# One stream of units for each of three attentions, with the next pair's preparation between the units, and ScalarE's short copy directly behind its exp

**Trace summary.** One profiled execution on the slowest core, in us unless ns is written; L12 is line 12 of the kernel. 1 busy time (PEld: TensorE's weight loads), 2 busy tenths in 40 slices (PEclk: granted clock), 3 DMA queues, 4 the chain that ended last, 5 costly groups with the idle time before them and its releaser, 6 DMA issues.

```text
span 1790.7 us, 25936 instructions
## 1 busy us (share of the span) xinstructions
PE 1496.2 (84%) x8925; PEld 1083.2 (60%) x8925; DVE 1062.5 (59%) x2273; ACT 728.9 (41%) x1214; POOL 103.0 (6%) x129
## 2 busy tenths in 40 slices
PE   6999999777779876787779999999988888888446
PEld 5665666555544443665566778787847484847345
DVE  3434434688777655778778161616167777775434
ACT  2312121456555654545442122222228474757122
POOL 0000000000000000001000000000000000000233
PEclk9999999888889997989989999999999899989579
DMA  9340000400000000000029500000000000000077
GB/s 322 104 141 0 0 0 0 158 12 11 11 0 1 1 1 12 12 3 8 11 98 342 163 1 2 1 2 2 31 6 2 6 0 5 0 5 0 22 250 232
DMA packets 56607, 88.58 MB, mean 49 GB/s; under 512 B 10419, under 2 KB 48428, under 8 KB 56366
## 3 DMA queue, kind: packets, MB, share of 16 engines
q1 hardware_dynamic: 54142, 72.08, 12.7%
q10 hardware_dynamic: 512, 11.11, 1.8%
q0 software_dynamic: 1872, 4.27, 0.6%
HBM read 65.74 MB, written 38.35 MB: 58 GB/s over the span
## 4 chain that ended last, share of the span: by engine, by line
issue 44%; PE 33%; DVE 9%; ACT 4%; DVEq 4%; DMA 2%; POOL 1%; ACTq 1%; SPq 1%; POOLq 0%
PE bank L1757 6%; PE bank L1758 6%; PE bank L1820 3%; PE bank L1577 3%; DVE plo L823 3%; PE bank L1597 2%; PE bank L1579 2%; DMA jx<-copy_routed 2%; PE bank L1531 2%; PE bank L1689 1%; ACT hq L1324 1%; ACTq L1323 1%; ACT phi L1265 1%; PE bank L1714 1%; DVEq L1018 1%
## 5 line engine op out<-in xcount | busy, mean ns | idle before, releaser
L823 DVE TENSOR_TENSOR plo<-e,phi 120x512 f16<-120x512 f32 x256 | 185.5, 741 | 85.7 <-ACT phi L1265 80.0
L1597 PE MATMUL bank<-Q,Kpad 128*120 128x256 f16 x1024 | 209.3, 287 | 8.6 <-ACT MBT L1257 8.6
L1271 ACT ACTIVATE e<-bank 120x512 f32<-120x512 f32 x256 | 152.7, 597 | 67.6 <-PE bank L1602 37.4
L778 DVE TENSOR_REDUCE MB<-bank 128x4 bf16<-128x480 f32 x256 | 149.9, 650 | 17.9 <-PE bank L1579 11.8
L1265 ACT ACTIVATE phi<-e 120x512 f16<-120x512 f32 x256 | 158.1, 623 | 0.0
L1577 PE MATMUL bank<-Kpad,Q 128*128 128x480 f16 x256 | 108.5, 424 | 56.3 <-issue 32.5
L1601 PE MATMUL bank<-MBT,selm 128*120 128x256 bf16 x512 | 143.8, 281 | 0.0
L1602 PE MATMUL bank<-MBT,sels 128*120 128x256 bf16 x512 | 143.8, 281 | 0.0
L1620 PE MATMUL bank<-V,phi 120*128 120x34 f16 (+1 forms) x1024 | 85.4, 176 | 56.1 <-DVE plo L823 55.0
L1597 PEld LDWEIGHTS bank<-Q,Kpad 128*120 128x120 f16 x1024 | 117.3, 138 | 10.7 <-ACT MBT L1257 10.7
L1495 PE MATMUL bank<-xT,winT 128*127 128x512 f32 (+1 forms) x256 | 114.8, 594 | 4.7 <-ACTq L1185 4.7
(11 more groups left out here) (270 smaller groups left out, 2907.8 us busy)
## 6 DMA issues: line engine op xcount, KB each, us to landing
copy_routed<-zeros SPq DMA_DIRECT2D x1, 17028.0 KB
jw<-copy_experts SPq DMA_DIRECT2D x23, 641.0 KB, 4.8
h1w<-copy_h1T SPq DMA_DIRECT2D x1, 4096.0 KB, 18.9
h2w<-copy_h2T SPq DMA_DIRECT2D x1, 4096.0 KB, 14.1
ctxp<-in_ctxT SPq DMA_DIRECT2D x13, 240.0 KB, 2.6
jx<-copy_routed SPq DMA_DIRECT2D x23, 132.0 KB, 4.9
m<-in_mask SPq DMA_DIRECT2D x9, 240.0 KB, 2.7
copy_experts<-in_w1e SPq DMA_DIRECT2D x2, 1024.0 KB
```

Source lines behind the costliest of these rows:

```text
L778: dve.tensor_reduce(MB[:, t, h0 // 8, SK + h0 % 8:SK + h0 % 8 + 4], bank[2 + n % 4][:, 0:4 * SK].rearrange("p (h k) -> p h k", h=4), AX.X, ...
L823: dve.tensor_tensor(plo[:, u % 3, :], e32[:, u % 3, :], phi[:, u % 3, :], ALU.subtract).then_inc(s.lo, 1)
L1271: act.activation(e32[:, u % 3, :], bank[2 + u % 4][0:SK, :], ACT.Exp).then_inc(s.exp, 1)
L1597: pe.matmul(ps, Kpad[:, v, r, g, b * SK:b * SK + SK], Q2[:, g, qs], start=(v == 0), stop=False)
```

**Timings so far.**

| what | value |
|---|---|
| median of three runs | 1794.96 us |
| profiled execution, its own time | 1792.7 us |
| span of the profile | 1790.7 us |
| PE busy | 1496.2 us (84%) |
| VectorE (DVE) busy | 1062.5 us (59%) |
| ScalarE (ACT) busy | 728.9 us (41%) |
| mean granted TensorE clock | 0.928 |
| maxima of the approximate scores, DVE | 149.9 us, 256 of 650 ns |
| low parts `plo`, DVE | 185.5 us, 256 of 741 ns |
| exponentials / short copies, ACT | 152.7 / 158.1 us, 256 each of 597 / 623 ns |

**Computes.**

```python
# layer 1 (16 heads; queries = layernorm(x), keys = values = ctx)
e = jnp.einsum('nqhd,nkhd->nhqk', q, k) / jnp.sqrt(jnp.float32(EMBED))
e = jnp.where(mask == 0, jnp.float32(-1e+20), e)
attn = jax.nn.softmax(e, axis=-1)
out = jnp.einsum('nhqk,nkhd->nqhd', attn, v)
...
# layer 2 (16 heads)
score = jnp.einsum('bhqd,bhkd->bhqk', _q, _k) * inv
score = score + mask.astype(score.dtype) * -1000000000.0
attn = jax.nn.softmax(score, axis=-1)
ctx = jnp.einsum('bhqk,bhkd->bhqd', attn, _v)
return ctx @ wo + bo
...
# layer 3 (32 heads): as layer 2, with scores = jnp.where(mask, NEG, scores)
```

**Change tried.** The hardware loops over the pairs are replaced by one unrolled list of steps for each attention, the same on all engines. A step has a unit of the present pair and a share of the work of its neighbours: the projection, splitting, maxima and transposes for the next pair, the keys and values of the one after it (late in the pair), and the transposes and the output projection of the one before (early in the pair). The steps of the pair number -1 hold the preparation of the first pair alone. Tiles that two pairs now share in time (`Kpad`, `Q2`, `MBT`, `V2`) are there twice, even and odd. The eight PSUM banks are dealt out anew: three for scores (four before), two for values (four), two for the approximate scores of the next pair (four; the first pair's keep four), one for transposes and the output projection. ScalarE makes `phi` of a unit directly behind that unit's `e32`, where before the exponential of the next unit stood between the two; VectorE makes a unit's `plo` two steps behind its scores. For layer 3 the padded low keys are made in eight single steps. The sums of values are read out eight times a pair, not four.

The diff, cut to its core (buffers, semaphores and the helpers for keys, queries and values are left out):

```diff
+        self.first, self.last = (3, 11) if heads == 16 else (3, 27)
+        self.turned = (5, 6) if heads == 16 else (6, 8)
+        self.projected = (7, 8) if heads == 16 else (10, 12)
+        self.flipped = (9, 10, 11, 13) if heads == 16 else (14, 18, 23, 29)
+        self.keyed, self.valued, self.columned = heads - 3, heads - 2, heads - 1
+        self.lows = (4, 5, 6, 7) if heads == 16 else (4, 6, 8, 10, 12, 14, 16, 18)
+        self.split, self.stated, self.normed = (5, 10, 12) if heads == 16 else (5, 20, 23)
+        self.checked = 12
         self.c0 = self.u0 = self.a0 = 0
+    def tiles(self, u):
+        return min(max(-(-self.approx * (u - self.first + 1) // (self.last - self.first + 1)), 0), self.approx)
...
-    V2 = put("V2", [SK, 2 * 16 * 2 * 17 + 1024], F16, at)
+    V2 = [put(f"V2_{n}", [SK, 2 * 32 * 2 * 9], F16, at) for n in ("even", "odd")]
...
+    Kpad3_even = put("Kpad3_even", [128, 2, 8, 4, 2 * SK], F16, at)
+    at = [kpad_at]
+    Kpad12 = [put(f"Kpad12_{n}", [128, 2, 4, 4, 2 * SK], F16, at) for n in ("even", "odd")]
+    at = [r3]
+    Kpad3_odd = put("Kpad3_odd", [128, 2, 8, 4, 2 * SK], F16, at)
+    Kpad = {"l1x": Kpad12, "l2x": Kpad12, "l3x": [Kpad3_even, Kpad3_odd]}
...
+    Q2 = {"l1x": [Q2_even, Q2_odd1], "l2x": [Q2_even, Q2_odd2], "l3x": [Q2_even, Q2_odd2]}
+    MBT = {"l1x": [MBT_even, MBT_odd1], "l2x": [MBT_even, MBT_odd2], "l3x": [MBT_even, MBT_odd2]}
...
@@ VectorE @@
+            def split_keys(j):
+                dve.wait_ge(s.k32, L.c0 + j + 1)
                 dve.tensor_copy(khi[:], k32[:])
                 dve.drain()
+                if j >= 1:
+                    dve.wait_ge(s.klow, L.c0 + j)
                 dve.tensor_tensor(klo[:], k32[:], khi[:], ALU.subtract)
+            def padded_keys(j, part):
+                if j >= 2 and part == 0:
+                    dve.wait_ge(s.sc, L.u0 + (j - 1) * n)
+                for r in range(part * HG // 2, (part + 1) * HG // 2):
+                    last = dve.tensor_scalar(K[j % 2][:, 0, r, :, :], khi[:], rm[:, r:r + 1], None, ALU.mult)
+                if part == 1:
+                    dve.drain().then_inc(s.kpad, 1)
...
+            def maxima(j, m):
+                t, h0 = m // hq, 4 * (m % hq)
+                dve.wait_ge(s.ap, L.a0 + j * L.approx + m + 1)
+                b = bank[(5, 6, 2, 3)[m % 4] if j == 0 else 5 + m % 2]
+                dve.tensor_reduce(MB[:, t, h0 // 8, SK + h0 % 8:SK + h0 % 8 + 4],
+                                  b[:, 0:4 * SK].rearrange("p (h k) -> p h k", h=4), AX.X, ALU.max).then_inc(s.red, 1)
...
+            def low_part(g):
+                dve.wait_ge(s.phi, L.u0 + g + 1)
+                dve.tensor_tensor(plo[:, g % 3, :], e32[:, g % 3, :], phi[:, g % 3, :], ALU.subtract).then_inc(s.lo, 1)
...
+            def projected(i, h):
+                if h == 0:
+                    dve.wait_ge(s.bo, L.c0 + i + 1)
+                dve.wait_ge(s.out, 2 * (L.c0 + i) + h + 1)
+                residual(i, h, bank[7][:, :]).then_inc(s.half if h == 0 else res_done, 1)
+            mask(0)
+            value_rows(0)
+            for step in range(-n, PAIRS * n + L.projected[1] + 1):
+                i, u = step // n, step % n
+                ahead, after, before = 0 <= i + 1 < PAIRS, 0 <= i + 2 < PAIRS, 0 <= i - 1 < PAIRS
+                if 0 <= step - 2 < PAIRS * n:
+                    low_part(step - 2)
+                sg, rest = (step - 3) // (n // 8) - 1, (step - 3) % (n // 8)
+                if rest == 0 and 0 <= sg < 8 * PAIRS:
+                    consume(sg)
+                sg, rest = (step - 4) // (n // 8) - 1, (step - 4) % (n // 8)
+                if rest == 0 and sg % 2 and 0 <= sg < 8 * PAIRS:
+                    normalise(sg)
+                if ahead and u == 0:
+                    split_keys(i + 1)
+                if ahead and u in (1, 2):
+                    if u == 1:
+                        dve.drain()
+                    padded_keys(i + 1, u - 1)
+                    low_queries(i + 1, u - 1)
+                if ahead:
+                    for m in range(L.tiles(u - 1), L.tiles(u)):
+                        maxima(i + 1, m)
+                if ahead and u == L.split:
+                    split_values(i + 1)
+                if L is not L1X and before and u in L.projected:
+                    projected(i - 1, L.projected.index(u))
+                if 1 <= i + 2 <= PAIRS and u == L.stated:
+                    norm_stats(ph, i + 1)
+                if 1 <= i + 2 <= PAIRS and u == L.normed:
+                    norm_rows(ph, i + 1)
+                if L is L2X and 0 <= i < PAIRS and u == L.checked:
                     dve.drain()
+                    low_bits(f12[:, i:i + 1, :], low12[:, 0:HID], lowmax[:, i:i + 1, 0])
+                    low_bits(h1w[:, 2 * i:2 * i + 2, :], low12[:, HID:3 * HID], lowmax[:, i:i + 1, 1])
+                if 1 <= i + 2 < PAIRS and u == L.valued:
+                    mask(i + 2)
+                if 1 <= i + 2 < PAIRS and u == L.columned:
+                    value_rows(i + 2)
...
@@ ScalarE @@
+            def exponential(g):
+                act.wait_ge(s.sc, L.u0 + g + 1)
+                if g >= 3:
+                    act.wait_ge(s.lo, L.u0 + g - 2)
+                act.activation(e32[:, g % 3, :], bank[2 + g % 3][0:SK, :], ACT.Exp).then_inc(s.exp, 1)
+            def high_part(g):
+                act.wait_ge(s.exp, L.u0 + g + 1)
+                if g >= 3:
+                    act.wait_ge(s.pv, L.u0 + g - 2)
+                act.activation(phi[:, g % 3, :], e32[:, g % 3, :], ACT.Copy).then_inc(s.phi, 1)
+            def output_columns(i, k):
+                act.wait_ge(s.oT, 2 * (L.c0 + i) + k + 1)
+                act.activation(oT[:, k, :], bank[7][:, :], ACT.Copy).then_inc(s.oTs, 1)
+            keys(0)
+            for step in range(-n, PAIRS * n + L.turned[1] + 1):
+                i, u = step // n, step % n
+                ahead, before = 0 <= i + 1 < PAIRS, 0 <= i - 1 < PAIRS
+                if 0 <= step - 1 < PAIRS * n:
+                    exponential(step - 1)
+                if 0 <= step - 1 < PAIRS * n:
+                    high_part(step - 1)
+                if ahead and u in (1, 2):
+                    high_queries(i + 1, u - 1)
+                if ahead and u in L.lows:
+                    low_keys(i + 1, L.lows.index(u))
+                if ahead and u in L.flipped:
+                    maxima_rows(i + 1, L.flipped.index(u))
+                if L is not L1X and before and u in L.turned:
+                    output_columns(i - 1, L.turned.index(u))
+                if 1 <= i + 2 < PAIRS and u == L.valued:
+                    keys(i + 2)
+                if 1 <= i + 2 <= PAIRS and u == L.columned:
+                    evacuate_xT(4 * ph + i + 3, 5)
...
-                def high_part(u):
-                    act.wait_ge(s.exp, i * L.units + L.u0 + (u + 1))
-                    if u >= 3:
-                        act.wait_ge(s.pv, i * L.units + L.u0 + (u - 2))
-                    act.activation(phi[:, u % 3, :], e32[:, u % 3, :], ACT.Copy).then_inc(s.phi, 1)
-                for u in range(L.units):
-                    act.wait_ge(s.sc, i * L.units + L.u0 + (u + 1))
-                    if u >= 3:
-                        act.wait_ge(s.lo, i * L.units + L.u0 + (u - 2))
-                    act.activation(e32[:, u % 3, :], bank[2 + u % 4][0:SK, :], ACT.Exp).then_inc(s.exp, 1)
-                    if u >= 1:
-                        high_part(u - 1)
-                high_part(L.units - 1)
-                with act.If(i < PAIRS - 1):
...
@@ TensorE @@
+            def approximate(j, m):
+                t, q = m // L.quarter, m % L.quarter
+                if m == 0:
+                    pe.wait_ge(s.mb, L.c0 + j + 1)
+                    pe.wait_ge(s.kpad, L.c0 + j + 1)
+                    pe.wait_ge(s.qlo, 2 * (L.c0 + j) + 2)
+                deep = 4 if j == 0 else 2
+                if m >= deep:
+                    pe.wait_ge(s.red, L.a0 + j * L.approx + m - deep + 1)
+                g, r0, b = 4 * q // HG, 4 * q % HG, t // 2
+                ps = bank[(5, 6, 2, 3)[m % 4] if j == 0 else 5 + m % 2][:, 0:4 * SK]
+                pe.matmul(ps, Q[j % 2][:, g, tok(t)], K[j % 2][:, 0, r0:r0 + 4, g, b * SK:b * SK + SK],
+                          start=True, stop=False)
+                pe.matmul(ps, identb[:], MB[:, t, 0, 0:SK].unsqueeze(1).broadcast_to([128, 4, SK]),
+                          start=False, stop=True).then_inc(s.ap, 1)
+            def transpose_maxima(j, t):
+                pe.wait_ge(s.red, L.a0 + j * L.approx + (t + 1) * L.quarter)
+                if t >= 1:
+                    pe.wait_ge(s.mbt, TT * (L.c0 + j) + t)
+                elif L is not L1X and j >= 2:
+                    pe.wait_ge(res_done, 4 * ph + j)
+                for h in range(L.sets):
+                    last = pe.transpose(bankh[7][:, h * 128:h * 128 + 128], MB[:, t, h, :], identb[:])
+                last.then_inc(s.mt, 1)
```

(135 more changed lines are left out.)

328 lines of the change are left out of this document (114 added, 214 removed).

**Outcome.** Faster: a run takes 3.3% less time than it did.

The changed kernel takes 1737.3 us (median of four runs, 1733.18 to 1738.42) where the kernel before takes 1795.43 us: a ratio of 0.9671, 95% interval 0.9653 to 0.9689, 58 us saved.

The account below looks back on a forecast made before the run. VectorE, 88% busy, was taken to bound the merged pairs: 3 x (4.5 + 7 + 14) = 76 us saved, less 3 us for the copy, so 1795 - 73 = 1722 us, 8 times in 10 between 1682 and 1762.

Parts of the forecast that it names:

- That VectorE would be nearly full in a merged pair, at 88%, with periods of 41, 53 and 70 us: Three attention stages: VectorE, taken as busiest engine, sets the merged periods, against 45.5, 60 and 84 us per pair before.
- That only the first preparation and the last tail would stay as they were: Each attention stage: only the first pair's preparation and last one's tail stay alone; three of four periods shrink.
- That the direct copy would cost a few us, since ScalarE is already full in the bare stream: Last pair of each stage, streaming alone: ScalarE waits for its own exponential before each copy; 3 us taken off.
- The other side, a time of 1805 us, in which a merged pair takes preparation plus stream plus bubbles: Merged pairs: in-order engines with few score and maxima banks add 1 or 2 us of bubbles; chance of slower 0.05.
- The sum: Three attention stages: 3 x (4.5 + 7 + 14) = 76 us saved, less 3 us, giving 1722 us.

**Why the prediction was right in time and wrong about the copy.**

The prediction was 1722 us with a range of 1682 to 1762; measured are 1737.3 us. The main cause of the 58 us is in two parts that each carry about half: the merged stream (31 us beside the direct copy, 25 without it) and ScalarE's short copy directly behind its own exponential (26 us alone, 32 in the merged stream). The prediction counted on the first and took the second for a small loss.

**That VectorE would be nearly full in a merged pair, at 88%, with periods of 41, 53 and 70 us: right in the main.** In the merged pair of the third attention VectorE is busy 60.50 of 68.60 us, which is 88%, and the periods are 41.3, 42.0 and 37.6 us in the first attention, 47.2, 50.6 and 45.5 in the second (shorter than forecast, VectorE 91 and 92% busy in the first two) and 68.6, 71.5 and 63.3 in the third. The 88% had been assumed and not read from a row, and it was met with the direct copy's help: with the copy late VectorE is busy 60.24 of 72.00 us in the same pair (84%). And VectorE is not alone there: TensorE's modelled busy time is 62.80 of the 68.60 us, so that for the third attention VectorE as the limit is argued and not shown. That the interleaving does it, and not the unrolled lists or the doubled tiles, was measured: the changed kernel with the preparation behind the units instead of between them takes 1820.5 us, 83 us more. Against pairs one after the other in the loops of before, with the same direct copy (1768.0 us), 31 us are left, since the step lists cost 52 us when nothing is interleaved, 35 of them in the first preparations.

**That only the first preparation and the last tail would stay as they were: wrong, and it hid how much the periods gave.** Against the true periods of before (48, 59 and 86 us; the forecast had divided the stages' time by four, 45.5, 60 and 84) the nine periods save 111 us, not 76. But the first low part of each attention comes 37, 41 and 54 us after its start where it came after 27, 29 and 38, so 37 us go back at once. The larger part of the reason stands in TensorE's timeline of the changed kernel, ahead of the first unit of the third attention:

```profile
1327.36 0.61 PE L1647 MATMUL bank<-identb,MB 128*128 128x128 bf16 x4 [1.27 <-DVE MB L814]
1327.76 5.76 PE L1597 MATMUL bank<-ctxp,wk 128*128 128x240 f32 x16
1333.35 1.89 PE L1611 MATMUL bank<-wv,ctxp 128*120 128x256 f32 x8
1335.12 1.10 PE L1492 MATMUL bank<-ident,xln 128*128 128x128 f32 x8
1336.05 0.38 PE L1664 MATMUL bank<-Q_even,Kpad_even 128*120 128x256 f16 x2
```

The last transposes of the first pair's maxima end at 1328 and its first scores start at 1336.05: keys, values and transposed rows of the second pair (L1597, L1611, L1492; 8.3 us from the first start to the scores) stand between, since a step list has its third pair's share at the end of each pair and the engine takes it in order. The first exponential comes 11.4 us behind the end of the pair's last maximum, where it came 2.9 us behind it before: 8.5 of the 15.5 us of this attention. Of the rest, 5.5 us lie ahead of that maximum (39.1 us from the attention's start to its end, against 33.6), with the second pair's normalisation, 3.2 us, among the maxima; and 1.4 us lie behind the first exponential, where VectorE makes keys and queries of the second pair before the first low part. With this work moved behind the first units the first low parts came 7.7, 8.1 and 9.7 us earlier, the first periods grew by 4.9, 7.6 and 6.9 us, and the kernel took 1727.9 us, 6 to 9 us less: a quarter to a third of these 25.5 us was lost time, the rest had merely changed its place.

**That the direct copy would cost a few us, since ScalarE is already full in the bare stream: wrong, by about 30 us, and this is the step that failed.** The pace did move as the forecast had it: 1.105 us a unit with the late copy, 1.145 with the direct one, because the copy waits for its own exponential. But the direct copy alone, in the kernel before, takes 1768.0 us (ratio 0.9865, 0.9829 to 0.9902), 26 us less, and taken out of the changed kernel it costs 32 us (1769.3). A stream that ran at ScalarE's pace would take 15 x 1.105 = 16.6 or 31 x 1.105 = 34.3 us; the streams of before took 19.1 to 20.7 and 37.7 to 38.6. The forecast looked at the steady stretch, in which ScalarE is full, and not at the two and a half to four us a pair in which it is not.

The cause is a closed loop over TensorE's order. A unit is two heads of one batch; ScalarE makes its exponential and its 16-bit copy (`phi`), VectorE its low part (`plo`). The scores of unit g+4 stand behind the values of unit g, and those wait for g's low part. With the late copy, counted from the start of exponential g: its copy ends at about 2.2 us (another unit's copy and exponential are in between), the low part at 3.0, values and scores of g+4 at about 4.3 (an estimate: in TensorE's rows the scores start about 0.3 us behind the end of the low part and take 0.9), and unit g+4 is due at 4 x 1.105 = 4.4 us. Whatever VectorE does besides (the 1.38 us of the normalised rows, the sums of values) falls straight into the stream. So does one low part in each of the first three pairs of the second and third attention, which takes 2.84 us instead of 0.69: it starts while an addition of 2.79 us runs on GpSimd, and the exponential that needs its buffer waits 1.64 us (kernel before, third attention, second pair; the long low part is the second of the three):

```profile
1437.80 4.05 DVE L823 TENSOR_TENSOR plo<-e,phi 120x512 f16<-120x512 f32 x3
1437.92 2.79 POOL L522 TENSOR_TENSOR x<-x,boB 128x1024 f32 x1 [4.52 <-DVEq L581]
1441.35 0.60 ACT L1271 ACTIVATE e<-bank 120x512 f32<-120x512 f32 x1 [1.64 <-DVE plo L823]
```

With the direct copy the same loop takes about 3.3 of 4 x 1.145 = 4.6 us, and 1.3 us of such work can be hidden. That the loop is the cause was measured: a fourth buffer for exponentials, copies and low parts, with the copy left late, took 1791.7 us and only turned the exponentials' waits for low parts (4.2 us in one stream) into waits for scores (4.8 us, from 1.6); with the values moved one unit further behind the scores as well, the copy still late, the kernel took 1764.2 us (ratio 0.9825, 0.9802 to 0.9849), its streams 16.9, 18.5 and 35.1 us (the 18.5 with that long low part in it). In the kernel with the direct copy alone the streams are 14.0 us shorter in sum. The other half of its 26 us is at the start of each pair, where the first low part comes 1.3 to 1.7 us after the first exponential instead of 2.0 to 2.9: 12.9 us over twelve pairs.

The Trainium skill's page "Perfetto Trace Analysis", section "Optimization Strategy", says that a kernel whose most-contended engine changes over time may gain by interleaving those regimes; by that, this case agrees, with 31 us for the merged stream against pairs one after the other, both with the direct copy. The same section says that a gap that repeats on the engine that should be saturated can mean that there is not enough memory for the next tile, by the number or the size of the buffers. Here the fourth buffer alone gave 3.7 us, 1.2 of them from shorter memsets, where the fourth buffer and one more unit of lag gave 31: the gap was not the buffers' alone, since the order of TensorE's instructions held the same loop.

**The other side, a time of 1805 us, in which a merged pair takes preparation plus stream plus bubbles: it did not come.** In-order waits did not add up within the steps: with VectorE busy 87 to 93% of the nine merged periods there is no room for that. **The sum** came out 15 us too low: 35 us more from the periods than forecast (of which the copy's share, by the merged stream with and without it, is 31), less 37 us at the first preparations, 9 in the last streams and 6 outside both, and the 3 us taken off for the copy did not have to be. That the total was near is luck: an overlooked gain and an overlooked cost are of one size.

**What to carry to other kernels.**

In a stream over several in-order engines, write down the closed loop (which instruction of unit g+k stands behind one that needs unit g), add its durations and compare with k times the pace: slack near zero means that every extra instruction on a side engine lengthens the stream, although the steady stretch shows the leading engine full. Before adding buffers find all arcs of that loop; here a fourth buffer was worth 4 us alone (1.2 of them from shorter memsets) and 31 together with one more unit of lag. When a loop over batches is turned into one merged stream, forecast the periods by the busiest engine's share (VectorE reached 87 to 93% here, and TensorE showed 92 to 93% in the third attention) and cost the first batch's start by itself, with all that the lists put ahead of its first unit.

**What had not been expected of the hardware.**

A ScalarE copy that reads the result of the exponential directly ahead of it on the same engine starts 0.61 us behind the start of that exponential, and a copy of another unit's result 0.49 us: the wait for its own result costs 0.12 us, of which the next exponential wins a good half back (it starts 0.54 us behind the copy's start instead of 0.61), so that a unit is only 0.04 us longer.

The long low parts of the kernel before come six times, each starting about 0.5 us into a GpSimd addition of 2.79 us and ending about 0.55 us behind its end. In the changed kernel two maxima ran beside the same addition in 0.65 us each, as long as elsewhere, while the low part behind them took 1.72 us. So it is not every VectorE instruction that is held up: of these two it is the low part, which reads both its inputs from SBUF tiles, and not the maximum, which reads a PSUM bank. Which property decides is not shown.
